# A byte and N-gram encoder, retention layers and routed experts on one core: 256-column N-gram sums, a bf16 byte product, another place for the scale of y, and new order tables

## The edit

- The N-gram sums run over both 128-token chunks of a half at once (256 columns). The gate for N-grams past the end of a batch is replaced by an index to an added row of zeros in the table.
- The byte product (one-hot times byte table) takes bf16 operands: the float32 table is split into three bf16 parts, two of them in the upper and lower 64 rows of one operand, the third in a second one.
- y times `gn_w` is copied to `zp` right behind its square; the spread group scales are transposed into the second half of bank a, and VectorE multiplies from there. The copy of the transposed scales falls away. The second norm of a layer is transposed into bank a too, and the waits that protected bank b move to its second FFN product.
- The routing writes its moments and tokens straight into `row`; the variance's EPS is added on VectorE, and the power is taken in place.
- All numbers that order the instructions are new and now differ by half (`AT`), with `EARLY` and `CLOSING` for the beginning and the end.

```diff
-LAGS = ((0, 11.91), (28.43, 40.35))
+LAGS = ((0.13, 11.99), (28.45, 40.29))
+EARLY = ((-15.83, 3.58), (12.53, 32.61))
+CLOSING = ((2.51, 3.01), (1.38, 3.83))
+AT = {
+    "act sq": ((18.03, 15.9, 15.93), (17.63, 14.56, 13.21)),
+    "dve z": ((27.16, 24.15, 22.82), (27.06, 24.88, 22.94)),
...
+        def at(name, h, l=0):
+            return AT[name][h][l]
...
-            yield early(embed(0, s, h)), FIRST + ROUTE
+            yield early(embed(0, s, h)), FIRST + ROUTE + LAGS[s][h] - EARLY[s][h]
...
-                        *[one_by_one(lag, *beside(s, h, embed, route)) for s, h, lag in streams],
+                        *[one_by_one(EARLY[s][h], *beside(s, h, embed, route)) for s, h, _ in streams],
...
 # gpsimd
-                pool.wait_ge(side_moments[s][h], side_norm(it, k))
-                link(pool.tensor_scalar(side_ve[s][:, CS[h]], side_mom[s][:, k, CS[h], 1], EPS, 1.0, ALU.add, ALU.mult))
-                pool.tensor_tensor(side_rstd[s][:, k, CS[h]], side_ve[s][:, CS[h]], const("half")[:, 0:2], ALU.pow)\
-                    .then_inc(side_scale[s][h], 1)
+            def rstd_in_place(ap):
+                return pool.tensor_tensor(ap, ap, const("half")[:, 0:2].unsqueeze(2), ALU.pow)
...
 # scalar, attend
                 act.wait_ge(y_p[s], nth(k, 2, h))
-                act.activation(sq[s][:, CS[h], :], chunks(bank_a(s, h))[:, 0:2, :], ACT.Square,
-                               scale=float(HD) ** -0.5).then_inc(y_sq[s], 1)
+                act.activation(sq[s][:, CS[h], :], chunks(bank_a(s, h))[:, 0:2, :], ACT.Square)
+                act.activation(zp[s][:, TS[h]], bank_a(s, h)[:, 0:2 * P], ACT.Copy, scale=param("gn_w", l))\
+                   .then_inc(y_sq[s], 1)
...
-                act.wait_ge(rT_y[s], nth(k, 2, h))
-                act.activation(zp[s][:, TS[h]], bank_b(s, h)[:, 0:2 * P], ACT.Copy,
-                               scale=param("gn_w", l)).then_inc(z_a[s], 1)
 # scalar, feed
-                norm_T(it, s, 2 * l + 1, h, bank_b(s, h), param("ln2_w", l), param("ln2_b", l))
+                norm_T(it, s, 2 * l + 1, h, bank_a(s, h), param("ln2_w", l), param("ln2_b", l))
...
 # vector, once
+            def split_pemb():
+                rest = pemb[:, :]
+                for n in range(3):
+                    link(dve.tensor_copy(pemb_part[:, n, :], rest))
+                    if n < 2:
+                        link(dve.tensor_tensor(pemb_rest[:, :], rest, pemb_part[:, n, :], ALU.subtract))
+                        rest = pemb_rest[:, :]
+                for n, rows in enumerate((slice(0, VOCAB), slice(VOCAB, P))):
+                    dve.tensor_copy(pemb_bf[rows, 0, :], pemb_part[rows, n, :])
+                dve.tensor_copy(pemb_bf[0:VOCAB, 1, :], pemb_part[0:VOCAB, 2, :])
+                link(dve.memset(pemb_bf[VOCAB:P, 1, :], 0.0))
...
 # vector, embed
-                    for i, c in enumerate(half_chunks(h)):
-                        w = gate[:, (0, 0, 0, 1)[c], g:g + 1]
-                        if g == 0:
-                            last = dve.tensor_scalar(acc[:, c, :], grams[s][:, g, c, :], w, None, ALU.mult)
-                        else:
-                            dve.wait_ge(acc_step[s][h], nth(it, 2 * NG, 2 * (g - 1) + i))
-                            last = dve.scalar_tensor_tensor(acc[:, c, :], grams[s][:, g, c, :], w, acc[:, c, :],
-                                                            ALU.mult, ALU.add)
-                        last.then_inc(acc_step[s][h], 1)
+                    if g == 0:
+                        last = dve.tensor_scalar(acc, grams[s][:, g, CS[h], :], gate[:, g:g + 1], None, ALU.mult)
+                    else:
+                        dve.wait_ge(acc_step[s][h], nth(it, NG, g - 1))
+                        last = dve.scalar_tensor_tensor(acc, grams[s][:, g, CS[h], :], gate[:, g:g + 1], acc,
+                                                        ALU.mult, ALU.add)
+                    last.then_inc(acc_step[s][h], 1)
...
 # vector, attend
-                dve.wait_ge(z_a[s], nth(k, 2, h))
-                link(dve.tensor_tensor(zp[s][:, ts], a[:, 0:2 * P], zp[s][:, ts], ALU.mult))
+                dve.wait_ge(rT_y[s], nth(k, 2, h))
+                link(dve.tensor_tensor(zp[s][:, ts], a[:, 2 * P:], zp[s][:, ts], ALU.mult))
...
 # vector, route
-                dve.tensor_copy(row[s][:, cs, H:H + 1].bitcast(I32), token[s][:, cs].unsqueeze(2))
-                dve.tensor_copy(row[s][:, cs, H + 1:H + 2], side_mom[s][:, 1, cs, 0:1])
-                dve.tensor_copy(row[s][:, cs, H + 2:H + 3], side_rstd[s][:, 1, cs].unsqueeze(2))
-                link(dve.memset(row[s][:, cs, H + 3:H + 4], 0.0))
...
 # tensor, embed
                 for c in half_chunks(h):
-                    mm(bank_b(s, h)[:, chunk(c % 2)], side_T[s][:, chunk(c)], param("enc_gram"), True, False)
-                    last = mm(bank_b(s, h)[:, chunk(c % 2)], onehot[s][:, chunk(c)], pemb[:, :], False, True)
+                    mm(bank_b(s, h)[:, chunk(c % 2)], side_T[s][:, chunk(c)], param("enc_gram"), c % 2 == 0, False)
+                for c in half_chunks(h):
+                    for n in range(2):
+                        last = mm(bank_b(s, h)[:, chunk(c % 2)], onehot[s][:, chunk(c)], pemb_bf[:, n, :], False, n * (c % 2) == 1)
...
 # tensor, attend
-                half_transposes(b, xn[s], h).then_inc(rT_y[s], 1)
+                half_transposes(a[:, 2 * P:], xn[s], h).then_inc(rT_y[s], 1)
 # tensor, feed
-                norm_T(it, s, 2 * l + 1, h, b)
+                norm_T(it, s, 2 * l + 1, h, a)
```

More of the change, by code:

```diff
@@ L59 @@
 LATER_GATHERS = (7.05, 12.5, 21.34, 22.17, 59.24, 65.47, 86.1, 94.55, 101.98, 104.91, 113.22, 119.36)
-LAGS = ((0, 11.91), (28.43, 40.35))
+LAGS = ((0.13, 11.99), (28.45, 40.29))
+EARLY = ((-15.83, 3.58), (12.53, 32.61))
+CLOSING = ((2.51, 3.01), (1.38, 3.83))
+AT = {
[4 rows of a table added]
+    "act qkT": ((-16.09, 11.55, 9.1), (9.62, 11.74, 10.73)),
[8 rows of a table added]
+    "dve rope": ((5.9, 7.87, 6.39), (6.56, 6.62, 8.53)),
[6 rows of a table added]
+    "act spread": ((22.14, 20.49, 22.99), (20.35, 21.05, 19.83)),
+    "pe rT_y": ((24.3, 23.2, 23.08), (24.48, 23.38, 22.64)),
+    "pool gr": ((24.96, 21.64, 24.88), (24.83, 21.82, 18.14)),
+    "pool rstd0": ((51.77,), (57.67,)),
+    "pool rstd": ((62.57,), (70.51,)),
+    "pool rstd_r": ((16.97,), (7.01,)),
[14 rows of a table added]
+    "pool scatter": ((98.5,), (101.64,)),
+    "act accT": ((26.72,), (27.22,)),
+    "act h0": ((46.45,), (41.18,)),
+    "act ss0": ((59.79,), (61.15,)),
+    "act rT": ((24.83,), (31.58,)),
+    "dve onehot": ((0.56,), (5.89,)),
+    "dve acc2": ((2.63,), (-79.01,)),
+    "dve acc4": ((7.19,), (7.13,)),
+    "dve mom0": ((47.79,), (51.47,)),
+    "dve x0": ((54.93,), (62.34,)),
+    "dve row": ((3.11,), (3.47,)),
+    "dve rn": ((18.94,), (10.8,)),
+    "dve pick": ((45.96,), (49.17,)),
+    "dve slot": ((61.41,), (63.79,)),
+    "pe accT": ((23.38,), (25.44,)),
+    "pe h0": ((40.44,), (42.45,)),
+    "pe rT": ((23.48,), (33.89,)),
+    "pe logits": ((44.06,), (45.06,)),
+    "pe places": ((59.99,), (61.99,)),
+}
 TILE = 512
@@ L84 @@
     ("cos", CH * 2 * H), ("sin", CH * 2 * H), ("causal", P), ("heads", P), ("eye", P),
-    ("before", P), ("gram_scale", NG), ("gram_valid", NG), ("vocab", 1), ("token", CH), ("rank", E),
+    ("before", P), ("gram_scale", NG), ("beyond", 1), ("vocab", 1), ("byte", 1), ("token", CH), ("rank", E),
     ("region", E), ("half", 16), ("tile", 64), ("gram_row", NG),
@@ L120, in constants @@
     c[:, CONST["gram_scale"]] = [0.5 / (n * NG) for n in GRAMS]
-    c[:, CONST["gram_valid"]] = [[(CH - 1) * P + p + n <= S for n in GRAMS] for p in i]
+    c[:, CONST["beyond"]] = np.where(i[:, None] % CH == CH - 1, NG * HASHES, 0)
     c[:, CONST["gram_row"]] = [k * HASHES for k in range(NG)]
-    c[:, CONST["parity"]] = (i[:, None] // HD) % 2 == np.arange(2)[None, :]
     c[:, CONST["vocab"]] = i[:, None]
+    c[:, CONST["byte"]] = i[:, None] % VOCAB
     c[:, CONST["token"]] = i[:, None] + np.arange(CH)[None, :] * P
@@ L162, in tower_program @@
         pemb = sb("pemb", [P, H])
-        gate = sb("gate", [P, 2, NG])
+        pemb_rest = sb("pemb_rest", [P, H])
+        pemb_part = sb("pemb_part", [P, 3, H], BF16)
+        pemb_bf = sb("pemb_bf", [P, 2, H], BF16)
+        gate = sb("gate", [P, NG])
         before_bf = sb("before_bf", [P, P], BF16)
@@ L185, in tower_program @@
         xb = two(sb, "xb", [P, S], I32)
-        onehot = two(sb, "onehot", [P, S])
+        onehot = two(sb, "onehot", [P, S], BF16)
         h0 = [two(sb, f"h0_{s}", [P, CH, H]) for s in range(2)]
@@ L192, in tower_program @@
         side_stats = two(sb, "side_stats", [P, CH, 6])
-        side_mom = two(sb, "side_mom", [P, 2, CH, 2])
-        side_ve = two(sb, "side_ve", [P, CH])
-        side_rstd = two(sb, "side_rstd", [P, 2, CH])
+        side_mom = two(sb, "side_mom", [P, CH, 2])
         Y1 = two(sb, "Y1", [P, CH, WIDE + 1])
@@ L208, in tower_program @@
```

(63 more changed lines are left out.)

182 lines of the change are left out of this document (89 added, 93 removed), and 30 rows, old and new, of the table AT.

## The computation

```python
# x: 32 batches of 512 bytes; H = 128, HEADS = 4, 3 layers, FFN = 512, 8 experts; all float32
def tok(x):
    byte_embeds = byte_emb[x]
    for i, n in enumerate((3, 4, 5, 6, 7, 8)):
        e = ngram_emb[i][hash(x, n) % 25000]
        acc[:, :s - n + 1] += e / n * sigmoid(ngram_gates[i])
    return concat([byte_embeds, acc / 6]) @ W_enc.T + b_enc
def msr(X):                                   # retention
    Q, K, V = xpos(X @ WQ), xpos(X @ WK), X @ WV
    Y = (Q @ K.T * decay) @ V                 # by head, HD = 32
    Yn = (Y - mean(Y)) / sqrt(var(Y) + EPS) * gn_w + gn_b      # by head
    G = X @ WG
    return G * sigmoid(G) * Yn @ WO
def layer(X):
    Y = msr(layernorm(X)) + X
    return gelu(layernorm(Y) @ w1 + b1) @ w2 + b2 + Y
h = tok(x)
h = h + layers(layernorm(h))
f = layernorm(h)
out = h + expert[argmax(f @ Wg + bg)](f)      # relu(f @ W1 + b1) @ W2 + b2
```

## Baseline

| | |
|---|---|
| time, median of 3 runs | 2497.04 us (2496.94 to 2498.17) |
| span of the profiled execution | 2495.6 us |
| PE (TensorE matmul) busy | 2263.5 us, 91%, 18256 matmuls |
| PEld (weight loads) | 1944.6 us, 78% |
| DVE (VectorE) | 1897.7 us, 76%, 6079 |
| ACT (ScalarE) | 1571.6 us, 63%, 4925 |
| POOL (GpSimd) | 1817.0 us, 73%, 1902 |
| chain that ended last | PE 61%, DVE 17%, POOL 9%, issue 6%, ACT 5%, DMA 2% |

### Profiler output for the unedited kernel

One profiled execution on the slowest core, in us unless ns is written; L12 is line 12 of the kernel. 1 busy time (PEld: TensorE's weight loads), 2 busy tenths in 40 slices (PEclk: granted clock), 3 DMA queues, 4 the chain that ended last, 5 costly groups with the idle time before them and its releaser, 6 DMA issues.

```text
span 2495.6 us, 52521 instructions
## 1 busy us (share of the span) xinstructions
PE 2263.5 (91%) x18256; PEld 1944.6 (78%) x18256; DVE 1897.7 (76%) x6079; ACT 1571.6 (63%) x4925; POOL 1817.0 (73%) x1902
## 2 busy tenths in 40 slices
PE   0389999999999999999999999999999999987874
PEld 0268888888888888888888888888888888875653
DVE  6357888888797978788888788887879797766442
ACT  0157776777767677676767677677676767753431
POOL 4786777777777777777777777777777765345776
PEclk9889999999999999999999999999999999998997
DMA  3722131313131222222221313131311010004653
GB/s 111 278 63 84 24 110 27 111 26 109 28 106 30 71 66 72 65 71 68 68 71 28 109 26 110 28 108 28 110 26 41 26 27 29 3 9 120 168 157 99
DMA packets 107332, 181.47 MB, mean 73 GB/s; under 512 B 23748, under 2 KB 46406, under 8 KB 106960
## 3 DMA queue, kind: packets, MB, share of 16 engines
q1 hardware_dynamic: 73296, 110.87, 13.4%
q0 software_dynamic: 33792, 67.45, 10.2%
HBM read 89.54 MB, written 90.78 MB: 72 GB/s over the span
## 4 chain that ended last, share of the span: by engine, by line
PE 61%; DVE 17%; POOL 9%; issue 6%; ACT 5%; DMA 2%; POOLq 0%; DVEq 0%; SPq 0%
PE psum L1119 52%; PE psum L1138 6%; POOL grams L573 4%; POOL out L638 3%; DVE hid L974 3%; DVE side_n L926 3%; PE psum L1187 2%; ACT hid L724 1%; DVE qk L953 1%; DVE hid L950 1%; DVE qk L949 1%; POOL gr L611 1%; ACT squares L665 1%; ACT qm L691 1%; DVE zp L984 1%
## 5 line engine op out<-in xcount | busy, mean ns | idle before, releaser
L573 POOL DMA_INDIRECT grams<-gram_table,idx_all x768 | 785.2, 1022 | 197.8 <-issue 189.9
L1119 PE MATMUL psum<-xT,lw 128*128 128x256 f32 x1920 | 482.8, 384 | 0.7 <-ACT xT L677 0.7
L1119 PE MATMUL psum<-lw,hid 128*128 128x129 f32 x3072 | 405.7, 277 | 0.9 <-ACT hid L724 0.9
L611 POOL TENSOR_TENSOR gr<-ms,con 128x8 f32<-128x8 f32 x192 | 326.9, 1702 | 105.8 <-DVE ms L979 103.0
L1119 PEld LDWEIGHTS psum<-lw,hid 128*128 128x128 f32 x3072 | 376.9, 192 | 21.0 <-issue 15.6
L584 POOL TENSOR_TENSOR rstd<-ss,con 128x2 f32<-128x2 f32 x320 | 232.4, 729 | 189.5 <-ACT squares L665 185.3
L1119 PEld LDWEIGHTS psum<-xT,lw 128*128 128x128 f32 x1920 | 339.0, 192 | 31.4 <-ACT xT L677 0.9
L724 ACT ACTIVATE hid<-psum,par 128x256 f32<-128x256 f32 x768 | 318.2, 478 | 21.1 <-PE psum L1119 17.6
L677 ACT ACTIVATE xT<-psum,par 128x256 f32<-128x256 f32 x384 | 215.5, 562 | 126.4 <-PE psum L1138 122.7
L1119 PE MATMUL psum<-lw,xT 128*128 128x256 f32 (+1 forms) x1536 | 291.8, 333 | 2.0 <-ACT xT L677 1.5
L1138 PE MATMUL psum<-con,xn 128*128 128x128 f32 x1152 | 239.2, 290 | 43.1 <-DVE xn L889 21.4
(11 more groups left out here) (187 smaller groups left out, 4822.2 us busy)
## 6 DMA issues: line engine op xcount, KB each, us to landing
routed_rows<-pad SPq DMA_DIRECT2D x265, 264.0 KB
grams<-expert_w SPq DMA_DIRECT2D x44, 321.0 KB, 3.0
grams<-gram_table,idx_all POOLq DMA_INDIRECT x768
grams<-routed_rows SPq DMA_DIRECT2D x44, 264.0 KB, 3.1
xb<-x SPq DMA_DIRECT2D x32, 256.0 KB
lw<-layer_w SPq DMA_DIRECT2D x1, 2503.5 KB, 12.1
routed_rows<-row,slot POOLq DMA_INDIRECT x128, 2.4
con<-consts SPq DMA_DIRECT2D x1, 1340.5 KB, 6.1
```

Source lines behind the costliest of these rows:

```text
L573: pool.indirect_dma_start(grams[s][:, g, c, :], None, gram_table, bass.IndirectOffsetOnAxis(ap=idx_all[:, g, at:at + 1], axis=0))\
L611: pool.tensor_tensor(gr[s][:, c], ms[s][:, c], const("half")[:, 0:n], ALU.pow).then_inc(y_r[s], 1)
L1119: return pe.matmul(dst, lhsT, rhs, start=start, stop=stop)
```

## Expected

The prediction took TensorE's fixed-order instruction stream to bound the kernel: 2497 us less 14 for the byte product and 13 for a third of TensorE's idle time gave 2470 us, range 2438 to 2497 us.

## On the chip

New time over old: 0.9821, so faster.

The kernel after takes 2452.56 us (median of 4, 2452.31 to 2452.99) against 2496.99 us: 44.4 us less, ratio 0.9821 with a 95% interval of 0.9808 to 0.9835. That is faster clear of the noise, by 1.8%. The lines of the page of the kernel after: span, busy time of the engines, and the chain that ended last.

The account below looks back on a forecast made before the run.

Parts of the forecast that it names:

- TensorE sets the end: Between 100 and 2230 us TensorE, busy 98%, sets the end; other engines count only where it waits for them.
- The byte product, forecast at 14 us: On TensorE, 128 float32 products (0.39 us each) become 256 bf16 ones (0.139 us each): 14 us less.
- The N-gram sums, not given a term of their own: On VectorE, 256-column operations save 25 us; not TensorE's time, so counted only through part of its idle time.
- The copy that leaves the chain to z: VectorE waited 33.2 us in 1200 for the transposed scale's copy, 59 us over the stage; the wait for the transposes stays.
- A third of the idle time, 13 us: TensorE is idle 39 us over 2130 us; relief of the other engines gives back a third, 13 us.
- The rival, tables that place waits badly, 58 us slower: One badly placed wait per layer, 0.3 us of TensorE in 192 half-layers: 2528 us; held unlikely, slower overall 0.14.

## Afterwards

### Why the direction and the range held, and which terms were mis-sized

The forecast was 2470 us, in a range of 2438 to 2497 us; measured were 2452.56 us. The main cause of the 44.4 us is the new order of the instructions, on steps that fit it. With every new step kept and only the old order numbers put back, the kernel took 2498.23 us, the time of the kernel before; the order is worth 45.7 us on these steps. TensorE's busy time fell by 25.7 us between those two kernels and its idle time by 19.4 us, at the same products. Nor does the new order gain without the steps: with the float32 byte product, the 128-column sums and the late copy put back at once (nearly the steps of the kernel before), the kernel took 2616.75 us. Whether an order made for the old steps would have gained as much was not tried, so the runs do not say that the gain needs these steps.

**TensorE sets the end: right, and one for one in the finished kernel.** The forecast had the end set by TensorE's stream of instructions. Adding 256 bf16 products of 128 columns to the finished kernel cost 13.3 us; putting the float32 byte product back cost 14.0 us, with 13.8 us more busy time. In the old order it was less than one for one: the bf16 product alone gave 8.7 us of the 14.3 that the starts of the records give.

**The byte product, forecast at 14 us: right in the kernel after, by luck in its parts.** I took 0.39 us for a float32 product and 0.139 us for a bf16 one, their shares of the busy time. The runs show 0.052 us for a bf16 record, hence 14.0/128 + 2 x 0.052 = 0.213 us for the float32 product. The traces agree: the next record starts 56 ns after a bf16 one and 112 ns after each of the two of a float32 product, 0.224 us. The float32 product and the two bf16 ones in its place were each set too high by about 0.17 us, and the difference came out right.

**The N-gram sums, not given a term of their own: the saving right, its worth left open.** I counted VectorE's 25 us (28 us measured) only within the 13 us for TensorE's idle time. The sums alone gave 6.0 us in the old order, and taking them back in the new one cost 9.4 us. VectorE does stand on the path in places: the sums were 3.4% of the chain in the layers of the kernel before, and at most 0.3% in the kernel after.

**The copy that leaves the chain to z: wrong as a gain on its own.** The forecast read VectorE's 33.2 us of waiting in 1200 as relief. Alone, with the banks it needs, this part made the kernel before 17.2 us slower, in part because the copy now delays the signal for the sums of squares: TensorE's weight loads waited 10.8 us in 1200 for it. The rest of the 17.2 us stays open. In the finished kernel that wait is down to 1.8 us, and its order does not bear the longer chain: with the copy back behind the transposes, at any of three places in ScalarE's list, the kernel took 2584 to 2634 us. With places made anew on VectorE and TensorE too it was not tried.

**A third of the idle time, 13 us: the term that was mis-sized.** All that the order and the helpers could give was counted against the 39 us that TensorE stood idle in the layers. The order took 19.4 us of idle time from the whole kernel, and also 25.7 us that the profile shows as busy. That was hardly work either: a float32 record of 128 columns is shown for 275 ns and more where the next can start 112 ns after it, so a start that is late by up to 0.165 us counts as busy. Summed over TensorE's records, such late starts fell from 128.1 to 102.5 us with the order. What held each of them back was not traced. So 98% busy left room: in 400 us TensorE got through 3278 records before and 3339 after. Together order and new steps gave 44 us, not 27.

**The rival, tables that place waits badly, 58 us slower: did not come about, but is real.** With TensorE's numbers alone put back to the old ones, the kernel took 2632.04 us, 179.5 us more, or 0.93 us in each of 192 half layers against the rival's 0.3. That run misplaces all of TensorE's parts and not one wait a layer, so it does not price the rival itself; it shows that the other streams' work beside a wait need not hide it, and that was the reason to hold the rival unlikely.

The Trainium skill, page "FP8 and Floating Point Precision", section "TensorE Precision Notes", has true float32 as four passes through the array. The traces agree: a float32 product's two records, 112 ns apart each, make 0.224 us, four times the 56 ns from one bf16 record to the next (by the run times 0.213 against 0.052 us).

### What to carry to other kernels

Where engines take fixed instruction lists and several streams interleave, the order is one object over all engines, to be set anew after each change of the steps. A good step can cost time in the old order (17 us here), a new order that leaves out one engine can cost more than all gains (179 us), and taking out a step that the new order was built on can too (132 us and more). Price a product by adding some to the finished kernel, or by the distance between the starts of its records in the trace, not by its share of the busy time. And where records are shown for longer than they keep the next one back, a high busy share can hide late starts.

### What the runs showed of the hardware

An added bf16 product of 128 columns cost 0.052 us at the full granted clock (1.00 in the layers), and the next record starts 56 ns after one, though its records show a mean of 0.223 us each and a share of 0.1 us of the busy time. The Trainium skill, page "TensorE: Matmul & The Clock Gate", section "Back-to-back issue gap", gives about 81 ns for each product of 128 columns in a stream with weight loads, and 56 ns for an isolated gap. The added products have weight loads of their own; both the 0.052 and the 0.056 us are near the second figure and below the first, so here the measurement decides.

The two records of a float32 product of 128 columns start 112 ns apart (median over 128 products of the kernel before) and are shown for about 275 ns each.

A VectorE multiply-add of 256 float32 columns took 0.482 us where one of 128 took 0.343 us; half the instructions saved 28 us of its busy time over the kernel, in the old order and the new, of which 6.0 and 9.4 us reached the end.
